# A graph kernel's first group of the tail: x1 turned before the third fold, first logarithm and fold in halves, more blanks, degrees read two steps earlier

## The chip, the cores and the metric

The kernel runs on one core of one Trainium2 chip. The metric is the device time of one execution in microseconds; the median of several runs is compared. The engines are called PE (TensorE, matrix multiplication), ACT (ScalarE), DVE (VectorE), POOL (GpSimd) and SP (SyncE, which issues transfers).

## What is computed

Two graph layers with a residual and a layer norm each, over 64 graphs of 128 nodes and 64 features:

```
h   = ssp(rbf(adj) @ W1 + b1); w = ssp(h @ W2 + b2)          # for every pair of nodes
x   = layernorm(x + sum_j x[i] * w[i, j])
deg = adj.sum(-1); L = eye - deg**-0.5 * adj * deg**-0.5     # Laplacian
res = sum_k T_k(L) @ x @ weight[k] + bias                    # Chebyshev, four orders
x   = layernorm(x + res)
```

rbf has 150 centres, ssp is softplus minus log 2. adj is sparse, and the kernel works only on the non-zero entries of each row.

## The kernel before

**Stages.** Sorting brings the non-zero entries of the rows forward and packs them into UNITS = 44 steps (units) of 1024 columns. A pipeline over the steps q = 0 to 43 then computes the pair network: PE builds the arguments (args), ACT takes an exponential, PE multiplies (layer1), ACT takes an exponential and a logarithm, PE multiplies (layer2), ACT takes the last exponential (L489), and DVE multiplies the result into running products PR (L1329, fresh ones at L1327). So the sum over neighbours is a product, whose logarithm is taken once at the end. While this runs, PE also fills in the degree columns: a pair of matmuls of a graph's LT with a column of ones gives one of the 64 degree columns in PM. DEG_PARTS says which graphs belong to the first and the second part (0 to 35, 36 to 63), DEG_STEPS over which steps each part is spread (the second over steps 34 to 42), DEG_TAKEN in which step of DVE's loop the part is read by `degrees` (seven small instructions, L1163 to L1169; the second part in step 43, ahead of the last product). At the end of step 43 PE turns the roots, finishes the layers and runs eight blanks (matmuls on zeros whose result nobody reads).

**The tail.** It works by groups of 8 graphs. For one group: ACT takes the logarithm of the products into one of two buffers LB (`logs`, L543); PE folds it (`fold`, 32 matmuls into PM); DVE adds the counts (`add_counts`, L1368); DVE or POOL multiplies by x (`times_x`, L1373, L1645); DVE centres (L1380, L1381); ACT squares (`squares1`, L566); DVE sums (`variance1`, L1386); ACT takes the root in two small instructions (`root1`, L571, L574); DVE scales to x1 (L1391, L1394); PE turns x1 (`transpose_x1`, 16 matmuls into PTPf); ACT copies it (`copy_x1t`, L551); PE multiplies the halves k of the group by the four weights (`weigh`, into Z1); ACT copies these terms (`copy_terms`, L559, 1024 elements); then three products with LT follow (`product2`, `product1`, `product0`), each with an add on DVE (L1399, L1403, L1410), and a second norm shared by POOL, ACT and DVE.

**Order.** Each engine runs its instructions strictly in the order in which they are written out, for several groups interleaved by hand, and waits on semaphores. Around the change the orders are:

- ACT: logs(0), logs(1), degree_roots (L639, L641: the logarithm of the degrees and `dinv`), squares1(0), root1(0), logs(2), squares1(1), copy_x1t(0), root1(1), copy_terms(0), copy_terms(1), logs(3), squares1(2), copy_x1t(1), root1(2), logs(4), and the loop over groups.
- PE: fold(0), flag_sum, 4 blanks, fold(1), 9 blanks, fold(2), 2 blanks, transpose_x1(0), 3 blanks, weigh of both halves of group 0, 4 blanks, and the loop, which begins with product2(0), transpose_x1(1), fold(3).
- DVE: a wait for both instructions of degree_roots, then add_counts(0), read_flag, times_x(0), centre(0), add_counts(1), variance1(0), scale1(0), centre(1), add_counts(2), variance1(1), scale1(1), centre(2), and the loop, which begins with take_s2(0), variance1(2), scale1(2), add_counts(3).
- POOL: divides the columns of LT by the degrees (L1608), for graphs from 32 on behind the second part of degrees; in the tail times_x from group 1 on.

Of the kernel before, what the change touches and what calls it, by code (L numbers as in the profile page):

```python
# [46 lines left out]
UNITS = ITEMS // OCT  # L47
# [99 lines left out]
LTB = 16  # L147
GR = 8

DEG_STEPS = [(17, 30), (34, UNITS - 1)]  # L150
DEG_TAKEN = [30, UNITS - 1]
DEG_PARTS = [(0, 36), (36, B)]


HG = GR // 2
LOGBUFS = 2
# [37 lines left out]
def build(nc, vx, at, at16, c_w, c_q, c_g, c_l, c_e, out):  # L194
# [5 lines left out]
    with ctx:  # L200
# [86 lines left out]
        s2s, xc1 = small(stf, 0), small(stf, 1)  # L287
# [58 lines left out]
        S = {n: sem(n) for n in names}  # L346


        groups = "log fold sf vx xc1 sq1 vs1 lv1 rs1 x1 xt xte p2 s2 p1 s1".split()
        pieces = "p0 xc2 xd2 xb2 sq2 vs2 lv2 rs2 fin".split()  # L350
        halves = "u uc".split()
        AGAIN = {**{n: GROUPS for n in groups}, **{n: len(PIECES) for n in pieces},
                 **{n: 2 * GROUPS for n in halves}, "out": 16 * len(PIECES), "ch": 2 * GROUPS}
        FAST = {n: 0 for n in AGAIN}
# [91 lines left out]
        def _(act):  # L446
# [89 lines left out]

            def tail(T, function, first=False):

                def logs(g):

                    if g >= LOGBUFS:
                        act.wait_ge(S["fold"], T["fold"] + g - LOGBUFS + 1)
                    nc.scalar.activation(LB[:, g % LOGBUFS, :, :].rearrange("p b m -> p m b"),  # L543
                                         PRODUCTS[:, :, GR * g:GR * g + GR], function)\
                        .then_inc(S["log"], 1)

                def copy_x1t(g):
                    act.wait_ge(S["xt"], T["xt"] + g + 1)
                    if g >= 2:
                        act.wait_ge(S["u"], T["u"] + 2 * g - 2)  # L550
                    nc.scalar.activation(x1t[:, g % 2, :, :], QT, ACT.Copy).then_inc(S["xte"], 1)  # L551

                def copy_terms(k):
                    g = k // 2
                    act.wait_ge(S["u"], T["u"] + k + 1)
                    if g >= len(US):
                        act.wait_ge(S["xc2"], T["xc2"] + g - len(US) + 1)
                    half = US[g % len(US)][:, HG * (k % 2):HG * (k % 2) + HG, :, :]
                    nc.scalar.activation(half.rearrange("p (s k) w c -> p s k (w c)", k=2), QU, ACT.Copy)\  # L559
                        .then_inc(S["uc"], 1)  # L560

                def squares1(g):
                    act.wait_ge(S["xc1"], T["xc1"] + g + 1)
                    if g >= 1:
                        act.wait_ge(S["vs1"], T["vs1"] + g)
                    nc.scalar.activation(sq1, xc1, ACT.Square).then_inc(S["sq1"], 1)  # L566

                def root(n, k, graphs, ready, logs_done, done):

                    act.wait_ge(S[ready], T[ready] + n + 1)  # L570
                    nc.scalar.activation(lnv[:, k, graphs], vs[:, k, graphs], ACT.Ln, bias=epsc[:, :], scale=1.0 / F)\  # L571
                        .then_inc(S[logs_done], 1)
                    act.wait_ge(S[logs_done], T[logs_done] + n + 1)
                    nc.scalar.activation(rs[:, k, graphs], lnv[:, k, graphs], ACT.Exp, scale=-0.5).then_inc(S[done], 1)  # L574

                def root1(g):
                    if g >= 1:
                        act.wait_ge(S["x1"], T["x1"] + g)
                    root(g, 0, slice(0, GR), "vs1", "lv1", "rs1")

                def root2(n):
                    if n >= 1:
                        act.wait_ge(S["fin"], T["fin"] + n)
                    root(n, 1, slice(*PIECES[n][1:]), "vs2", "lv2", "rs2")

                def squares2(n):
                    g, lo, hi = PIECES[n]
                    act.wait_ge(S["xb2"], T["xb2"] + n + 1)
                    if g >= 1 and lo == 0:
                        act.wait_ge(S["vs2"], T["vs2"] + n)  # L590
                    nc.scalar.activation(sq2[:, lo:hi, :], xc2s[:, g % 2, lo:hi, :], ACT.Square).then_inc(S["sq2"], 1)

                for g in range(2):
                    logs(g)
                if first:
                    degree_roots()
                squares1(0)
                root1(0)
                logs(2)
                squares1(1)  # L600
                copy_x1t(0)
                root1(1)
                copy_terms(0)
                copy_terms(1)
                logs(3)
                squares1(2)
                copy_x1t(1)
                root1(2)
                logs(4)
                for g in range(GROUPS):  # L610
                    if first and g == GROUPS - 1:
                        act.wait_ge(S["s_fl"], 1)
                        verdict.append(act.value_load(flag[0:1, 0:1]))
                    if g >= 2:
                        root2(g - 2)
                    if g + 1 < GROUPS:
                        copy_terms(2 * g + 2)
                    if g + 3 < GROUPS:
                        squares1(g + 3)
                    if g + 3 < GROUPS:  # L620
                        root1(g + 3)
                    if g + 1 < GROUPS:
                        copy_terms(2 * g + 3)
                    if g + 5 < GROUPS:
                        logs(g + 5)
                    if g >= 1:
                        squares2(g - 1)
                    if g + 2 < GROUPS:
                        copy_x1t(g + 2)
                root2(GROUPS - 2)  # L630
                squares2(GROUPS - 1)
                root2(GROUPS - 1)
                squares2(GROUPS)
                root2(GROUPS)
# [27 lines left out]
        def _(pe):  # L662
# [3 lines left out]
            def keep_awake(n, bank=Z2):  # L666

                for _ in range(n):
                    mm(bank[:, 0:512], blank[:, 0:128], blank[:, :])
# [189 lines left out]
            def tail(T, first=False):  # L859

                def fold(g):

                    pe.wait_ge(S["log"], T["log"] + g + 1)
                    if g >= 1:
                        pe.wait_ge(S["sf"], T["sf"] + g)
                    for b in range(GR):
                        for half in (slice(0, 64), slice(64, 128)):
                            last = mm(QF[half, b, :], LB[:, g % LOGBUFS, b, half], twice)
                    last.then_inc(S["fold"], 1)
# [12 lines left out]
                def weigh(k, s):  # L882

                    g, pairs = k // 2, HG // 2
                    if s == 0:
                        pe.wait_ge(S["xte"], T["xte"] + g + 1)
                        if k >= 1:
                            pe.wait_ge(S["uc"], T["uc"] + k)
                    for a in range(2):
                        rows = slice(64 * a, 64 * a + 64)  # L890
                        last = mm(QU[:, s, a, :], x1t[rows, g % 2, pairs * (k % 2) + s, :],
                                  wu[rows, :, :].rearrange("p w c -> p (w c)"))
                    if s == pairs - 1:
                        last.then_inc(S["u"], 1)

                def products(o, g, what, lo=0, hi=GR):

                    for b in range(lo, hi):
                        for half in (slice(0, 64), slice(64, 128)):
                            last = mm(o[half, b, :], LT[:, GR * g + b, half], what[:, b, :])  # L900
                    return last

                def product2(g):
                    pe.wait_ge(S["uc"], T["uc"] + 2 * g + 2)
                    pe.wait_ge(S["s_lts"], 2 * g + 2)
                    if g >= 1:
                        pe.wait_ge(S["s2"], T["s2"] + g)
                    products(P2, g, US[g % len(US)][:, :, 3, :]).then_inc(S["p2"], 1)

                def product1(g):  # L910
                    pe.wait_ge(S["s2"], T["s2"] + g + 1)
# [11 lines left out]
                def awake(n):  # L923
                    if first:
                        keep_awake(n, Z2[:, 512:1024])

                fold(0)
                if first:
                    flag_sum()
                awake(4)  # L930
                fold(1)
                awake(9)
                fold(2)
                awake(2)
                transpose_x1(0)
                awake(3)
                if first:
                    pe.wait_ge(S["s_wl2"], 1)
                for k in range(2):
                    for s in range(2):  # L940
                        weigh(k, s)
                awake(4)
                if first:
                    pe.wait_ge(S["s_fl"], 1)
                for g in range(GROUPS):
# [26 lines left out]
                product0(GROUPS - 1)  # L972
                product0(GROUPS)

            keep_awake(8, Z1)
            tail(FAST, first=True)

            with pe.If(verdict[0] != 0):
# [816 lines left out]
```

## Time and profile before

| | us |
|---|---|
| median of three runs | 306.22 (305.95 to 306.6) |
| profiled execution, device time | 307.99 |
| its span in the profile | 306.2 |
| PE busy | 259.2 (85%) |
| ACT busy | 224.1 (73%) |
| DVE busy | 201.7 (66%) |
| POOL busy | 164.3 (54%) |

Busy shares are averages over stages with different limits. A timeline row shows the start and the length of a group of instructions on one engine and, in brackets, how long the engine stood idle before it and what ended the wait. The granted clock of PE is a share of its full 2.4 GHz; 0.50 is the lower level, 1.2 GHz.

### The profile page before, as it was taken

How to read it: one execution, taken by the hardware profiler on the slowest of the kernel's cores; microseconds unless marked ns; L12 is line 12 of the kernel's file. 1: busy time of each engine (PE TensorE's matmuls, PEld its weight loads, DVE VectorE, ACT ScalarE, POOL GpSimd, SP SyncE). 2: the span in 40 equal slices, each digit the busy share in tenths (PEclk: the TensorE clock that was granted, in tenths of full speed). 3: DMA queues.
4: the chain of work that ended last, by engine and by line, in shares of the span. 5: the costliest groups of instructions: out<-in, count | busy, mean ns of one | idle time of the engine just before them, and what ended most of it. 6: DMA issues, size and time to landing. Idle time of an engine off the chain costs nothing.

```text
span 306.2 us, 6845 instructions
## 1 busy us (share of the span) xinstructions
PE 259.2 (85%) x2535; PEld 119.5 (39%) x2542; DVE 201.7 (66%) x592; ACT 224.1 (73%) x273; POOL 164.3 (54%) x219
## 2 busy tenths in 40 slices
PE   6998878797978999999969999986786787797970
PEld 3762212221212333333113333324455676675750
DVE  4809778759997287255485699876646666783354
ACT  3348949487999999999996999955576777444522
POOL 6224768786878767771069920000304657887541
PEclk9569979597999999999997999996999999999996
DMA  6600578956693371297310000000000001111113
GB/s 219 211 2 26 150 83 124 82 116 93 116 93 97 96 149 20 54 153 56 92 49 2 0 2 0 1 3 0 3 0 2 2 2 36 36 36 36 37 40 74
DMA packets 24746, 18.35 MB, mean 60 GB/s; under 512 B 19814, under 2 KB 21302, under 8 KB 24710
## 3 DMA queue, kind: packets, MB, share of 16 engines
q1 hardware_dynamic: 21430, 11.35, 19.9%
q0 software_dynamic: 2928, 6.00, 11.4%
q10 hardware_dynamic: 352, 0.53, 0.5%
q8 instruction: 22, 0.36, 0.5%
q14 instruction: 14, 0.11, 0.2%
HBM read 13.76 MB, written 2.10 MB: 52 GB/s over the span
## 4 chain that ended last, share of the span: by engine, by line
PE 38%; POOL 24%; issue 12%; ACT 11%; DVE 11%; DMA 3%; ACTq 0%; POOLq 0%; DVEq 0%
PE Z L664 29%; POOL V L1600 12%; PE PM L664 8%; ACT V L543 3%; DVE PR L1329 2%; POOL junk L1645 2%; POOL SRT L1661 2%; POOL LT L1608 2%; ACT h L483 2%; DMA V<-in_vx,idx 1%; ACT t L479 1%; DMA V<-in_vx 1%; DVE junk L1368 1%; DVE vs L1386 1%; POOL SRT L1653 1%
## 5 line engine op out<-in xcount | busy, mean ns | idle before, releaser
L1600 POOL DMA_INDIRECT V<-in_vx,idx x61 | 62.5, 1024 | 26.7 <-issue 17.2
L1329 DVE SCALAR_TENSOR_TENSOR PR<-y,PR 128x128 f32<-128x128 f32 (+5 forms) x83 | 52.3, 639 | 31.7 <-ACT y L489 30.4
L664 PE MATMUL Z<-e,cw 64*64 64x512 f32 x352 | 51.5, 658 | 1.2 <-ACT t L479 1.2
L489 ACT ACTIVATE y<-Z 128x1024 f32<-128x1024 f32 x44 | 45.4, 1032 | 9.7 <-PE Z L664 9.7
L473 ACT ACTIVATE e<-Z 128x1024 f32<-128x1024 f32 x44 | 45.1, 1025 | 9.8 <-PE Z L664 9.8
L664 PE MATMUL Z<-h,cw 64*64 64x512 f32 x352 | 50.0, 639 | 0.0
L479 ACT ACTIVATE t<-Z 128x1024 f32<-128x1024 f32 x44 | 45.4, 1032 | 4.9 <-PE Z L664 4.8
L483 ACT ACTIVATE h<-t 128x1024 f32<-128x1024 f32 x44 | 46.8, 1063 | 0.1
L1645 POOL TENSOR_TENSOR junk<-junk,X 128x512 f32<-128x512 f32 x7 | 8.9, 1272 | 61.9 <-DVE junk L1368 61.9
L664 PE MATMUL Z<-PT,cq 99*128 99x512 bf16 x88 | 28.1, 402 | 6.5 <-DVE PT L1077 6.3
L1053 DVE MAX8 SRT<-V 128x8 f32<-128x128 f32 x93 | 21.6, 276 | 13.0 <-DMA V<-in_vx,idx 12.9
L664 PE MATMUL Z<-wu,h 64*128 64x256 f32 x128 | 18.2, 400 | 11.8 <-ACT h L551 7.4
L664 PE MATMUL Z<-ones,b2rows 65*128 65x512 bf16 x88 | 27.9, 401 | 0.0
L664 PEld LDWEIGHTS PM<-onec,LT 128*128 128x128 f32 x128 | 15.9, 191 | 18.8 <-issue 17.0
L1608 POOL TENSOR_TENSOR LT<-LT,rdeg 128x512 f32<-128x512 f32 x16 | 20.3, 1288 | 0.0
L664 PEld LDWEIGHTS Z<-ones,b2rows 65*128 65x128 bf16 x88 | 5.2, 99 | 36.9 <-issue 25.3
L371 POOL COPY D<-SRT 128x4 f32<-128x4 f32 (+12 forms) x31 | 6.4, 249 | 24.6 <-DVE SRT L1053 24.6
L664 PE MATMUL Z<-blank 128*128 128x512 bf16 x56 | 16.8, 427 | 2.5 <-issue 1.3
L664 PE MATMUL PM<-onec,LT 128*128 128x1 f32 x128 | 17.8, 254 | 0.9 <-DVE rid L1122 0.9
L543 ACT ACTIVATE V<-PR 128x1024 f32<-128x1024 f32 x8 | 15.8, 2002 | 2.3 <-DVE PR L1329 2.3
L664 PEld LDWEIGHTS Z<-wu,h 64*128 64x128 f32 x128 | 11.7, 186 | 14.9 <-ACT h L551 8.1
L664 PEld LDWEIGHTS Z<-h,cw 64*64 64x64 f32 x352 | 9.4, 136 | 19.9 <-issue 18.2
(201 smaller groups left out, 414.2 us busy)
## 6 DMA issues: line engine op xcount, KB each, us to landing
LT<-in_at SPq DMA_DIRECT2D x8, 512.0 KB, 5.2
PR<-in_at SPq DMA_DIRECT2D x8, 256.0 KB, 5.4
X<-V SPq DMA_DIRECT2D x122, 16.0 KB
out_y<-X SPq DMA_DIRECT2D x7, 256.0 KB, 2.6
V<-in_vx,idx POOLq DMA_INDIRECT x61, 5.3
cw<-in_c_w ACTq DMA_DIRECT2D x1, 417.5 KB, 3.8
cq<-in_c_q SPq DMA_DIRECT2D x1, 288.0 KB, 4.5
cl<-in_c_l SPq DMA_DIRECT2D x1, 288.0 KB, 3.0
```

The lines of the kernel that those rows point to most:

```text
L371: last = eng.tensor_copy(D[:, at:at + n * live, :].rearrange("p (n t) s -> p n t s", n=n), sorted_slots(tile, live, 2 * lev, 2 * lev + 2 * ...
L473: nc.scalar.activation(e[:, k, :], Z0[:, :], ACT.Exp).then_inc(S["s_e"], 1)
L479: nc.scalar.activation(t[:, :], Z1[:, :], ACT.Exp).then_inc(S["s_t"], 1)
L483: nc.scalar.activation(h[:, k, :], t[:, :], ACT.Ln, bias=1.0).then_inc(S["s_h"], 1)
L489: nc.scalar.activation(y[:, k, :], z[:, :], ACT.Exp).then_inc(S["s_y"], 1)
L543: nc.scalar.activation(LB[:, g % LOGBUFS, :, :].rearrange("p b m -> p m b"), PRODUCTS[:, :, GR * g:GR * g + GR], function)\
L664: return nc.tensor.matmul(o, w, r, start=start, stop=stop)
L1053: V_.max(sorted_slots(a, 1, 8 * k, 8 * k + 8)[:, 0, :], V[:, a, 0:N]).then_inc(S["s_mx"], 1)
L1329: ins = V_.scalar_tensor_tensor(dst, src, 1.0, dst, ALU.add, ALU.mult)
L1600: G.indirect_dma_start(V[:, a, :], None, vx_r, bass.IndirectOffsetOnAxis(ap=idx[:, a - FIX:a - FIX + 1], axis=0))\
L1608: G.tensor_tensor(LT[:, b:b + 4, :], LT[:, b:b + 4, :], rdeg[:, b:b + 4].unsqueeze(2).broadcast_to([128, 4, N]), ALU.mult)\
L1645: G.tensor_tensor(v, v, X[:, GR * g:GR * g + GR, :], ALU.mult).then_inc(S["vx"], 1)
```

## The change

Five edits, all in the orders described above:

1. The second part of the degree columns is spread over steps 34 to 40 instead of 34 to 42, and DVE reads it in step 41 instead of 43.
2. The blanks between the pair network and the tail go from 8 to 14; in the tail, 4 become 3 behind fold(0), 9 become 12 behind fold(1), 2 ahead of the turn and 4 behind the weighing are dropped.
3. The logarithm of group 0 is taken in two halves of four graphs. The semaphore `log` counts halves, and fold(0) waits for each half by itself.
4. On PE transpose_x1(0) and weigh(0, 0), weigh(0, 1) come ahead of fold(2), and the weighing of the second half comes behind it. On ACT copy_x1t(0) comes ahead of squares1(1).
5. product2 waits for the two halves of the terms one after the other instead of for both at its start.

```
-DEG_STEPS = [(17, 30), (34, UNITS - 1)]
-DEG_TAKEN = [30, UNITS - 1]
+DEG_STEPS = [(17, 30), (34, UNITS - 3)]
+DEG_TAKEN = [30, UNITS - 3]
...
-                def logs(g):
+                def logs(g, lo=0, hi=GR):
...
-                    nc.scalar.activation(LB[:, g % LOGBUFS, :, :].rearrange("p b m -> p m b"),
-                                         PRODUCTS[:, :, GR * g:GR * g + GR], function)\
-                        .then_inc(S["log"], 1)
+                    nc.scalar.activation(LB[:, g % LOGBUFS, lo:hi, :].rearrange("p b m -> p m b"),
+                                         PRODUCTS[:, :, GR * g + lo:GR * g + hi], function)\
+                        .then_inc(S["log"], (hi - lo) // HG)
...
-                for g in range(2):
-                    logs(g)
+                logs(0, 0, HG)
+                logs(0, HG, GR)
+                logs(1)
                 if first:
                     degree_roots()
                 squares1(0)
                 root1(0)
                 logs(2)
+                copy_x1t(0)
                 squares1(1)
-                copy_x1t(0)
                 root1(1)
...
                 def fold(g):
-                    pe.wait_ge(S["log"], T["log"] + g + 1)
+                    pe.wait_ge(S["log"], T["log"] + 2 * g + (1 if g == 0 else 2))
...
                     for b in range(GR):
+                        if g == 0 and b == HG:
+                            pe.wait_ge(S["log"], T["log"] + 2)
...
                 def product2(g):
-                    pe.wait_ge(S["uc"], T["uc"] + 2 * g + 2)
...
-                    products(P2, g, US[g % len(US)][:, :, 3, :]).then_inc(S["p2"], 1)
+                    for n in range(2):
+                        pe.wait_ge(S["uc"], T["uc"] + 2 * g + n + 1)
+                        last = products(P2, g, US[g % len(US)][:, :, 3, :], HG * n, HG * n + HG)
+                    last.then_inc(S["p2"], 1)
...
-                awake(4)
+                awake(3)
                 fold(1)
-                awake(9)
-                fold(2)
-                awake(2)
+                awake(12)
                 transpose_x1(0)
                 awake(3)
                 if first:
                     pe.wait_ge(S["s_wl2"], 1)
-                for k in range(2):
-                    for s in range(2):
-                        weigh(k, s)
-                awake(4)
+                weigh(0, 0)
+                weigh(0, 1)
+                fold(2)
+                weigh(1, 0)
+                weigh(1, 1)
...
-            keep_awake(8, Z1)
+            keep_awake(14, Z1)
             tail(FAST, first=True)
```

## Rows read from the trace of the kernel before

**Rows 1.** The page, chain of work that ended last, shares by engine.

```profile
PE 38%; POOL 24%; issue 12%; ACT 11%; DVE 11%; DMA 3%; ACTq 0%; POOLq 0%; DVEq 0%
```

**Rows 2.** Timeline of PE, steps 40 to 43: start, us, what, count, idle before.

```profile
188.62 0.83 PE L664 MATMUL PM<-onec,LT 128*128 128x1 f32 x6
189.31 0.59 PE L664 MATMUL Z<-PT,cq 99*128 99x512 bf16 x2
...
196.20 1.05 PE L664 MATMUL PM<-onec,LT 128*128 128x1 f32 x8
197.18 1.09 PE L664 MATMUL Z<-e,cw 64*64 64x512 f32 x8
```

**Rows 3.** Timeline of ACT, end of the pair network.

```profile
195.31 1.02 ACT L479 ACTIVATE t<-Z 128x1024 f32<-128x1024 f32 x1
...
203.92 1.02 ACT L489 ACTIVATE y<-Z 128x1024 f32<-128x1024 f32 x1 [1.14 <-PE Z L664]
```

**Rows 4.** Timeline of DVE, steps 41 to 43.

```profile
200.95 0.82 DVE L1329 SCALAR_TENSOR_TENSOR PR<-y,PR 128x640 f32<-128x640 f32 x1 [2.27 <-ACT y L489]
...
204.61 0.18 DVE L1163 TENSOR_SCALAR pos<-PM 128x28 f32<-128x28 f32 x1
...
206.02 1.22 DVE L1329 SCALAR_TENSOR_TENSOR PR<-y,PR 128x1024 f32<-128x1024 f32 x1
```

**Rows 5.** Timeline of ACT, first group of the tail.

```profile
207.28 3.77 ACT L543 ACTIVATE V<-PR 128x1024 f32<-128x1024 f32 x2 [2.34 <-DVE PR L1329]
...
214.37 0.63 ACT L566 ACTIVATE t<-PT 128x512 f32<-128x512 f32 x1 [2.98 <-DVE PT L1381]
...
216.94 1.95 ACT L543 ACTIVATE V<-PR 128x1024 f32<-128x1024 f32 x1
...
223.61 1.02 ACT L559 ACTIVATE e<-Z 128x1024 f32<-128x1024 f32 x1 [0.89 <-PE Z L664]
...
226.87 2.05 ACT L543 ACTIVATE V<-PR 128x1024 f32<-128x1024 f32 x1
```

**Rows 6.** Timeline of DVE, first group of the tail.

```profile
211.48 0.69 DVE L1368 TENSOR_TENSOR junk<-PM,C 128x512 f32<-128x512 f32 x1 [2.64 <-ACT dinv L641]
...
215.17 0.69 DVE L1368 TENSOR_TENSOR junk<-PM,C 128x512 f32<-128x512 f32 x1 [0.83 <-PE PM L664]
215.78 0.67 DVE L1386 TENSOR_REDUCE vs<-t 128x8 f32<-128x512 f32 x1
...
217.35 0.69 DVE L1394 TENSOR_TENSOR h<-PT,rsq 128x512 f32<-128x512 f32 x1
...
220.75 0.68 DVE L1386 TENSOR_REDUCE vs<-t 128x8 f32<-128x512 f32 x1
```

**Rows 7.** Timeline of PE, first group of the tail.

```profile
218.94 1.15 PE L664 MATMUL PM<-cw,V 128*64 128x64 f32 x32 [1.55 <-ACT V L543]
...
220.56 1.09 PE L664 MATMUL PTPf<-V,h 128*64 128x128 f32 x16
...
222.44 1.13 PE L664 MATMUL Z<-wu,h 64*128 64x256 f32 x8
224.78 1.14 PE L664 MATMUL Z<-wu,h 64*128 64x256 f32 x8 [1.20 <-ACT e L559]
225.85 1.04 PE L664 MATMUL Z<-blank 128*128 128x512 bf16 x4
```

**Rows 8.** Stretches: length, busy PE, PEld, DVE, ACT, POOL, granted clock, DMA, GB/s.

```profile
158.76:160.71 1.95, 0.01 (x1) 0.01 (x1) 1.95 (x9) 1.95 (x3) 1.81 (x5) 1.00 0.00 0
160.71:164.33 3.62, 3.62 (x18) 1.17 (x19) 2.94 (x6) 1.82 (x2) 2.90 (x1) 0.53 0.00 0
205.68:209.30 3.62, 0.01 (x1) 0.00 (x1) 3.06 (x6) 2.02 (x2) 0.00 (x0) 0.92 0.00 0
209.30:211.28 1.98, 1.98 (x34) 1.86 (x34) 0.00 (x0) 1.95 (x3) 0.00 (x0) 0.50 0.00 0
231.20:233.56 2.36, 0.00 (x1) 0.03 (x1) 1.03 (x2) 2.21 (x2) 1.25 (x2) 1.00 0.00 0
```

More of the change, by code:

```diff
@@ L346, in build @@
         S = {n: sem(n) for n in names}
-        groups = "log fold sf vx xc1 sq1 vs1 lv1 rs1 x1 xt xte p2 s2 p1 s1".split()
+        groups = "fold sf vx xc1 sq1 vs1 lv1 rs1 x1 xt xte p2 s2 p1 s1".split()
         pieces = "p0 xc2 xd2 xb2 sq2 vs2 lv2 rs2 fin".split()
-        halves = "u uc".split()
+        halves = "u uc log".split()
         AGAIN = {**{n: GROUPS for n in groups}, **{n: len(PIECES) for n in pieces},
```

## Prediction

> **What bounds the kernel now.** Read the chain of waits on the page first: PE has the largest share, but POOL, ACT and DVE follow [rows 1], so no single engine sets the time; every stage must be read by itself. Then read the three timelines around the change, in order of time. I write T0 for the moment at which ACT starts the first logarithm of the tail (L543), 207.28 us [rows 5].
>
> Steps 34 to 42: PE, by the degree columns. In a step that carries three of them the six column matmuls are followed by the next arguments 0.69 us later, and nothing on PE waits [rows 2]; so a column costs 0.69 / 3 = 0.23 us of an engine without slack. Step 42 carries four and lasts 0.98 us before the first layer of step 43 can start [rows 2].
>
> Steps 42 and 43: the last exponential of layer 2 ends at 203.92 + 1.02 = 204.94, but the last product of DVE starts only at 206.02: the seven small instructions of the degrees, begun at 204.61, lie between [rows 3, 4]. That is 206.02 - 204.98 = 1.04 us with a 0.04 hand-over, on the path, while the same engine stood idle for 2.27 us in front of the product of step 41 [rows 4].
>
> First group of the tail: the first add of DVE starts at 211.48 and its wait ended with `dinv`, not with the fold [rows 6]: the two full logarithms and then the two instructions of degree_roots on ACT. Later the next add waited 0.83 us for the second fold, which ran on a slow clock: a fold takes 1.98 us at granted clock 0.50 (the 1.2 GHz level) against 1.15 us later [rows 6, 7, 8]. From logs(3) at 226.87 on, T0 + 19.59 [rows 5], neither the waits nor the order of the loop over groups are touched, so I take the change in time to be the shift of that instruction.
>
> **Part 1, the degree columns and their reading.** The 28 columns move from nine steps (eight of three, one of four) into seven steps of four. Seven steps get one column each: 7 x 0.23 = +1.61 us on PE up to the first layer of step 41. Upper bound: the fourth column at 0.98 - 0.69 = 0.29 us gives 2.03; lower bound 0, if waits that the records do not show swallow it. I take 1.61, since six column matmuls followed by arguments are the nearest row. Behind it, steps 41 and 42 carry nothing. The chain then is ACT's: its last first-layer exponential before the end ran 195.31 to 196.33 without idle time [rows 3], moves with PE by 1.61, and releases the first layer of step 43 at 196.33 + 1.61 + 0.07 = 198.01, where before the columns of step 42 held it until 197.18 [rows 2]: +0.83. The work from there to the last exponential is unchanged, so that one ends at 204.94 + 0.83 = 205.77.
>
> The degrees (206.02 - 204.61 = 1.41 us on DVE [rows 4]) go to the hole in front of the product of step 41. It is 2.27 us long [rows 4]; its front edge (step 40) moves by at most 1.61, its back edge by 0.83, which leaves 1.49: the reading is hidden, by 0.08 us only. If the cover is gone, the product of step 41 is late by what sticks out, and the last product has about 0.3 us of room behind it (its engine is free 204.61 - 200.95 = 3.66 us behind the product of step 41, so at 205.4). The input is ready, as the columns end in step 40. No DMA moves; POOL needs the second part only for graphs from 32 on, much later. The last product then starts at 205.77 + 0.04 = 205.81 against 206.02: **T0 moves by -0.21 us** (bounds of the column price: -1.82 to +0.21).
>
> **Part 2, blanks 8 to 14.** They cover PE until about 208, instead of the idle 3.62 us of now in which the clock fell [rows 8]. The first fold then runs at full clock. By itself this is worth nothing: the first add waits for `dinv`.
>
> **Part 3, halves of the first logarithm and fold.** Nobody reads the early half to advantage: degree_roots stays behind all three logarithms, and DVE's tail stays behind degree_roots. The cost is one more instruction on ACT. No row shows such a half. Nearest: 512 elements take 0.63 us, 1024 take 1.02 [rows 5], so two halves cost 1.26 - 1.02 = 0.24 more at most, and they overlap at their ends; I take 0.20. Bounds: 0 (exactly half each) and +1.95 (each half as long as a whole, since both walk the same 128 rows of the buffer, four values wide instead of eight [rows 5]). The Trainium skill, SBUF — State Buffer, Door 1: The DMA port swizzle, states that SBUF has 16-byte lines and that accesses are slowed by each crossing to a new one; four float values are one such line, so by it a half reads half the lines and stays near the lower bound, and the sum would be 0.20 us less. No run so far shows it.
>
> **Part 4, x1 turned ahead of the third fold.** Worked from T0, each step by two rows. The first add starts at 4.20 + 0.20 = 4.40. To the squares 2.89 (211.48 to 214.37): 7.29 [rows 5, 6]. The second fold is no longer late: it may start after the first add (0.69 us [rows 6]), at 5.13, and even at the slow 1.98 us ends by 7.1, before DVE is free for the second add. So the first variance starts when its squares end: 7.29 + 0.63 + 0.03 = 7.95 (before: 8.50). Variance to x1 1.57 (215.78 to 217.35): 9.52 [rows 6]; x1 is written in 0.69 + 0.05: the turn starts at 10.26, behind the blanks. Turn to weigh 1.88 (220.56 to 222.44): 12.14, three microseconds earlier than now (15.16) [rows 7]. That is the intended gain, but it isn't kept. The third fold is now queued on PE behind the weighing: 12.14 + 1.07 = 13.21 (by the spacing 224.78 to 225.85 [rows 7]), before 11.66. DVE's third add waits for that fold, and behind it on DVE, in order, stands the second variance: fold to variance 1.81 (218.94 to 220.75): 15.02, before 13.47 [rows 6, 7]. Behind the second variance stands root1(1) on ACT, and behind that copy_terms(0): variance to the next large ACT instruction 1.16 (215.78 to 216.94): 16.18, before 16.33 [rows 5, 6]. From copy_terms(0) to logs(3) 3.26 (223.61 to 226.87) [rows 5]: **19.44, before 19.59: -0.15 us.** The second product now begins on half its input and ends about 0.7 us earlier, but fold(3) behind it waits for logs(3) anyway; hidden.
>
> **Sum.** -0.21 - 0.15 = -0.36 us. The profiled execution took 307.99 us, 306.2 of them span; the median of the runs is 306.22, 1.77 below it. The difference is carried to the median: 306.22 - 0.36 = **305.9 us**, no change that can be measured (0.2% is 0.61 us: faster is below 305.6, slower above 306.8).
>
> **Rivals.** (1) Columns for nothing: PE's steps 34 to 40 have slack that the records hide, as their ends are modelled. Then T0 moves by -1.82, the sum is -1.97, **304.3 us**. Against it: no idle time is shown there, and the spacing is even. (2) The clock falls in the new hole on PE: the third fold ends at 13.21 + 1.15 = 14.36, and weigh(1) waits for copy_terms(0) until 16.18 + 1.17 = 17.35: 2.99 us with nothing to do, where 1.20 us lie now [rows 7]. Idle 1.95 us at 158.76 was followed by clock 0.53; idle 2.36 us at 231.20 was not [rows 8]. If it falls before weigh(1), its 1.14 us becomes 1.14 x 1.98 / 1.15 = 1.96, +0.82; the half product, the turn and fold(3) behind it (0.58 + 1.07 + 1.15) also take 1.72 times as long, and fold(3) ends some 0.3 us too late for its add: +1.1, so 306.22 - 0.36 + 1.1 = **307.0 us**, slower. It decides from the moment of the fall: after weigh(1) it costs nearly nothing. The Trainium skill, TensorE: Matmul & The Clock Gate, What's actually happening, states that the slow clock is the default and that only activity lifts it; by that rule a longer hole is a risk, and this change makes the longest one of the tail's first group; rows 8 bear it out in one hole and not in the other. (3) The clock already falls between the halves and the second fold, as PE works less than half the time there: fold(1) then ends at 7.1 and the twelve blanks, 12 x 0.26 = 3.1 us (four took 1.04 at 225.85 [rows 7]), take up to 1.72 times as long, 5.4, to 12.5 instead of 9.4: the turn is 2.2 us late, **308.1 us** at the worst, near the forecast where the clock returns soon. (4) Each half of the logarithm costs a whole one: 1.75 more than taken, **307.6 us**.
>
> **How the numbers follow.** Forecast 0.47 (its own range 305.2 to 306.5: 0.12 of it below 305.6), columns for nothing 0.13, clock in the hole 0.20 (0.14 of it above 306.8), clock ahead of the second fold 0.13 (0.08 above), whole halves 0.07. Faster 0.12 + 0.13 = 0.25; slower 0.14 + 0.08 + 0.07 = 0.29, with 0.01 of the forecast's upper edge 0.30; same 0.45. The range leaves out part of the first rival below and of the last two above: 304.5 to 307.5.
>
> **What would show it.** Right: column steps at 4.02 us instead of 3.79; the last product 0.04 us behind the last exponential; first add still released by `dinv`, 4.4 us behind the first logarithm; weigh(0) near T0 + 12.1 and copy_terms(0) near T0 + 16.2, with variance1(1) behind add_counts(2) as the reason; logs(3) near T0 + 19.4. Wrong: column steps that stay at 3.79, a granted clock of 0.5 between 210 and 228, halves above 1.2 us, or a loop over groups that gets shorter or longer though logs(3) only shifts.

## The result, and the profile after

| | before | changed |
|---|---|---|
| median of four runs, us | 306.09 (305.34 to 306.6) | 309.25 (308.74 to 311.21) |
| profiled execution, device time | 307.99 | 309.45 |
| its span | 306.2 | 307.6 |
| ratio, 95% interval | | 1.0102 (1.0060 to 1.0144) |

The time lies 3.2 us above before, outside the range of the prediction. Two later comparisons of the same two kernels with more runs gave 0.9969 (0.9923 to 1.0015) and 1.0020 (0.9981 to 1.0058). Ratios leave out runs more than 1.5% above the fastest of the same kernel, which in the first of these two sets was half of the changed kernel's runs, so that the 0.9969 flatters it. The larger sets do not resolve a difference, and 3.2 us is more than they bear out.

Where the two profiled executions part: the exponential of step 36 (L473) starts at 167.49 instead of 167.97, where nothing of the change has held it yet (the first fuller column step stands just ahead of it on PE, but ACT runs into it without idle time); from there T0 comes after 39.13 us instead of 39.31; from T0 to the last write of DVE it takes 97.90 instead of 95.72; the rest is 0.12 shorter. -0.48 - 0.18 + 2.18 - 0.12 = +1.4, the difference of the spans. The exponential, the add of group 7 and the last write, first before and then changed:

```profile
167.97 1.01 ACT L473 ACTIVATE e<-Z 128x1024 f32<-128x1024 f32 x1
...
267.90 0.68 DVE L1368 TENSOR_TENSOR junk<-PM,C 128x512 f32<-128x512 f32 x1
...
303.00 0.43 DVE L1438 TENSOR_TENSOR X<-SRT,rs 128x256 f32<-128x256 f32 x1 [0.66 <-ACT rs L574]
```

```profile
167.49 1.02 ACT L473 ACTIVATE e<-Z 128x1024 f32<-128x1024 f32 x1
...
268.10 0.68 DVE L1372 TENSOR_TENSOR junk<-PM,C 128x512 f32<-128x512 f32 x1
...
304.52 0.43 DVE L1442 TENSOR_TENSOR X<-SRT,rs 128x256 f32<-128x256 f32 x1 [0.66 <-ACT rs L574]
```

Timeline of PE, changed kernel (start, us, what, count, idle before):

```profile
189.47 1.05 PE L665 MATMUL PM<-onec,LT 128*128 128x1 f32 x8
190.38 0.59 PE L665 MATMUL Z<-PT,cq 99*128 99x512 bf16 x2
...
197.56 1.09 PE L665 MATMUL Z<-e,cw 64*64 64x512 f32 x8 [0.89 <-ACT t L479]
...
218.62 1.13 PE L665 MATMUL Z<-wu,h 64*128 64x256 f32 x8
219.68 1.15 PE L665 MATMUL PM<-cw,V 128*64 128x64 f32 x32
223.85 2.08 PE L665 MATMUL Z<-wu,h 64*128 64x256 f32 x8 [3.02 <-ACT e L559]
225.86 2.31 PE L665 MATMUL Z<-e,LT 128*64 128x64 f32 x32
227.95 1.92 PE L665 MATMUL PTPf<-V,h 128*64 128x128 f32 x16
...
277.66 1.94 PE L665 MATMUL Z<-wu,h 64*128 64x256 f32 x8 [2.16 <-ACT h L551]
279.53 1.92 PE L665 MATMUL Z<-junk,LT 128*64 128x64 f32 x32
```

A column step now has four columns in 0.91 us (189.47 to 190.38), and the first layer of step 43 waits for ACT, as worked out [rows 2]. The weighing of the first half starts 3.2 us earlier from T0 than in [rows 7], and then PE stands still for 3.02 us ahead of the second half, which takes 2.08 us instead of 1.14. The same happens once more at 277.66 in the loop.

Stretches of the changed kernel (length, busy PE, PEld, DVE, ACT, POOL, granted clock, DMA, GB/s):

```profile
220.83:223.85 3.02, 0.00 (x1) 0.03 (x1) 2.16 (x5) 1.42 (x3) 1.26 (x1) 0.90 0.00 0
223.85:230.20 6.35, 6.28 (x69) 5.33 (x70) 2.73 (x4) 3.63 (x4) 0.00 (x0) 0.51 0.00 0
275.49:277.66 2.17, 0.01 (x2) 0.01 (x1) 0.51 (x1) 1.11 (x2) 0.97 (x1) 1.00 0.00 0
277.66:281.38 3.72, 3.72 (x41) 2.84 (x41) 0.78 (x2) 1.53 (x3) 2.83 (x3) 0.54 0.23 54
```

The clock falls to the 1.2 GHz level inside the first hole (0.90 as a mean, 0.51 behind it) and right behind the second. Timelines of DVE and ACT, changed kernel, against [rows 4 to 6]:

```profile
199.57 0.18 DVE L1167 TENSOR_SCALAR pos<-PM 128x28 f32<-128x28 f32 x1
...
205.36 1.22 DVE L1333 SCALAR_TENSOR_TENSOR PR<-y,PR 128x1024 f32<-128x1024 f32 x1 [0.23 <-ACT y L489]
...
210.84 0.69 DVE L1372 TENSOR_TENSOR junk<-PM,C 128x512 f32<-128x512 f32 x1 [2.66 <-ACT dinv L642]
...
220.88 0.69 DVE L1372 TENSOR_TENSOR junk<-PM,C 128x512 f32<-128x512 f32 x1 [2.69 <-PE PM L665]
221.49 0.67 DVE L1390 TENSOR_REDUCE vs<-t 128x8 f32<-128x512 f32 x1
```

```profile
206.62 3.79 ACT L543 ACTIVATE V<-PR 128x512 f32<-128x512 f32 x3 [1.29 <-DVE PR L1333]
...
222.71 1.01 ACT L559 ACTIVATE e<-Z 128x1024 f32<-128x1024 f32 x1
...
226.89 2.01 ACT L543 ACTIVATE V<-PR 128x1024 f32<-128x1024 f32 x1
```

The degrees are read in the hole, the last product is released by the last exponential, the first add is still released by `dinv`, and the third add waits 2.69 us for the third fold with the second variance behind it.

### The profile page after: what moved, and what is told of

Same layout as the page of the kernel before. It is cut to its first block, busy times and chain, and to the rows that moved or that the text cites. A ratio compares the mean times of both kernels' runs of the same rounds, so it can differ in the third digit from the quotient of the medians.

```text
span 307.6 us, 6861 instructions
## 1 busy us (share of the span) xinstructions
PE 262.6 (85%) x2544; PEld 120.8 (39%) x2544; DVE 201.9 (66%) x592; ACT 224.1 (73%) x274; POOL 164.1 (53%) x219
## 4 chain that ended last, share of the span: by engine, by line
PE 45%; DVE 20%; ACT 13%; POOL 10%; issue 9%; DMA 2%; ACTq 0%; DVEq 0%; POOLq 0%
PE Z L665 36%; PE PM L665 7%; DVE PR L1333 4%; ACT V L543 3%; DVE SRT L1057 2%; ACT h L483 2%; ACT y L489 2%; ACT t L479 2%; POOL junk L1649 2%; POOL LT L1612 2%; POOL SRT L1665 2%; DVE junk L1372 2%; PE PTPf L665 1%; POOL V L1604 1%; PE PTPf L788 1%
## 5 line engine op out<-in xcount | busy, mean ns | idle before, releaser
L473 ACT ACTIVATE e<-Z 128x1024 f32<-128x1024 f32 x44 | 45.2, 1027 | 9.8 <-PE Z L665 9.8
L665 PE MATMUL Z<-PT,cq 99*128 99x512 bf16 x88 | 28.8, 411 | 6.6 <-DVE PT L1081 6.4
L665 PE MATMUL Z<-wu,h 64*128 64x256 f32 x128 | 19.9, 432 | 14.6 <-ACT h L551 9.1
L665 PEld LDWEIGHTS Z<-wu,h 64*128 64x128 f32 x128 | 12.5, 200 | 17.6 <-ACT h L551 9.8
L665 PE MATMUL Z<-blank 128*128 128x512 bf16 x65 | 18.0, 413 | 1.2 <-DVE blank L1031 1.2
L665 PEld LDWEIGHTS Z<-e,cw 64*64 64x64 f32 x352 | 9.8, 139 | 21.6 <-issue 21.5
```

The lines of the kernel that those rows point to most:

```text
L473: nc.scalar.activation(e[:, k, :], Z0[:, :], ACT.Exp).then_inc(S["s_e"], 1)
L665: return nc.tensor.matmul(o, w, r, start=start, stop=stop)
```

## The experiments

The points of the first group are given from T0, as differences of starts in the timelines. "Last add" is the add of group 7 (L1368, in the changed kernel L1372), "last write" the last instruction of DVE (L1438, L1442). Each kernel was also timed beside the kernel before.

### before_again: the kernel before, once more

> The kernel before, unchanged, for a second profile of it. Theory A (the profiled execution of before was an unlucky one, about 1.8 us above the timed runs): this profile has a span near 304.3 us, with the missing time either ahead of step 35 or in the first group of the tail. Theory B (the profile of before is typical and the timed runs differ in something outside the span): span near 306.2 us again.

Span 305.3; T0 39.32 us behind the exponential of step 36, logs(3) at T0 + 20.31, last write at T0 + 95.87; ratio 0.9975 (0.9938 to 1.0011). Theory A is not borne out in its number. But the first group of before varies by itself: here the second fold ran at full clock (second add 7.18, before 7.89), while the turn took 1.98 us at the slow one and put logs(3) 0.72 later. The chain of the prediction rests on one such case.

### degrees_alone: edit 1

```
-DEG_STEPS = [(17, 30), (34, UNITS - 1)]
-DEG_TAKEN = [30, UNITS - 1]
+DEG_STEPS = [(17, 30), (34, UNITS - 3)]
+DEG_TAKEN = [30, UNITS - 3]
```

> Before with edit 1 alone: second part of the degree columns over steps 34 to 40, read in step 41. By the prediction's sum: column steps 4.0 us instead of 3.79, the last product 0.2 us earlier from step 35 on, the rest as before: 0.2 us faster. If the whole loss of 3.2 us lies in the fuller steps, this one shows it: 3 us slower.

T0 39.12 us behind the exponential of step 36: 0.19 to 0.20 earlier than in the two profiles of before, forecast 0.21. The fuller steps do not carry the loss. Ratio 0.9961 (0.9918 to 1.0004). logs(3) stands at T0 + 18.88: the second fold was early enough for the second add to start at 7.17, and the clock happened to be up through the turn and the weighing. Timeline of DVE:

```profile
205.23 1.23 DVE L1329 SCALAR_TENSOR_TENSOR PR<-y,PR 128x1024 f32<-128x1024 f32 x1 [0.21 <-ACT y L489]
...
210.69 0.69 DVE L1368 TENSOR_TENSOR junk<-PM,C 128x512 f32<-128x512 f32 x1 [2.65 <-ACT dinv L641]
```

### order_alone: edit 4

```
 (before; on ACT copy_x1t(0) ahead of squares1(1); on PE:)
-                fold(2)
-                awake(2)
                 transpose_x1(0)
...
-                for k in range(2):
-                    for s in range(2):
-                        weigh(k, s)
-                awake(4)
+                weigh(0, 0)
+                weigh(0, 1)
+                fold(2)
+                weigh(1, 0)
+                weigh(1, 1)
```

> Before with edit 4 alone: x1 turned and half of it weighed ahead of the third fold, the copy of x1 ahead of the squares; logarithms, degrees and the other blanks as before. Clock theory: a hole of about 3 us on PE ahead of weigh(1), in which the clock falls in most runs: 1 to 3 us slower than before. If the order is harmless by itself: within 0.3 us of before.

Stretches, as above:

```profile
219.70:222.77 3.07, 0.05 (x3) 0.04 (x1) 2.17 (x5) 1.42 (x3) 1.26 (x1) 1.00 0.00 0
222.77:225.06 2.29, 1.13 (x9) 0.76 (x9) 1.34 (x2) 1.12 (x2) 0.00 (x0) 0.93 0.00 0
225.06:228.33 3.27, 3.27 (x49) 3.27 (x51) 1.25 (x2) 2.21 (x2) 0.00 (x0) 0.53 0.00 0
```

The hole is there, 3.02 us, with the order alone. The clock fell behind weigh(1): logs(3) at T0 + 19.30, but the product and the turn behind it were slow. Without edit 5 the product waits for both halves, and it started at T0 + 19.50 against 18.30 in changed_third below, where the clock also fell behind weigh(1), some 0.9 us earlier. The fourth add came at 24.86 against 23.99; last write T0 + 96.30. Ratio 1.0032 (0.9984 to 1.0080): too wide to tell either expectation from the other.

### changed_again and changed_third: the changed kernel, twice more

> The changed kernel, unchanged, for a second profile and for a ratio from more runs. Clock theory: the hole of 3.0 us ahead of weigh(1) is there again; the clock falls in it or within weigh(1) or right behind it, so T0 to logs(3) lies between 19.3 and 20.3 us, and the time is 0 to 1.2% above before. If instead the loss were fixed work, T0 to logs(3) is 20.3 us every time and the time 1.0% above before.

> The changed kernel, a third look. Clock theory: the fall in the hole is decided by where it comes in time, which differs between executions; so T0 to logs(3) is 20.3 us if the clock is down at weigh(1), as in the two looks so far, and 19.3 us if not. If the hole brings the fall every time, it is 20.3 us a third time.

| from T0, us | before | forecast | changed | changed_again | changed_third |
|---|---|---|---|---|---|
| first add | 4.20 | 4.40 | 4.22 | 4.22 | 4.22 |
| first variance | 8.50 | 7.95 | 7.79 | 7.80 | 7.79 |
| turn of x1 | 13.28 | 10.26 | 10.11 | 10.12 | 10.11 |
| weigh, first half | 15.16 | 12.14 | 12.00 | 12.00 | 11.99 |
| second variance | 13.47 | 15.02 | 14.87 | 14.87 | 14.86 |
| copy_terms(0) | 16.33 | 16.18 | 16.09 | 16.09 | 16.08 |
| logs(3) | 19.59 | 19.44 | 20.27 | 20.28 | 19.32 |
| last add | 60.62 | 60.47 | 61.48 | 61.49 | 60.30 |
| last write | 95.72 | 95.57 | 97.90 | 97.89 | 95.41 |

(The last two of the forecast are before less its 0.15.) Timelines of PE, ACT and DVE and stretches of changed_third:

```profile
224.17 1.13 PE L665 MATMUL Z<-wu,h 64*128 64x256 f32 x8 [3.02 <-ACT e L559]
225.24 2.31 PE L665 MATMUL Z<-e,LT 128*64 128x64 f32 x32
```

```profile
206.94 3.79 ACT L543 ACTIVATE V<-PR 128x512 f32<-128x512 f32 x3 [1.29 <-DVE PR L1333]
...
226.26 2.00 ACT L543 ACTIVATE V<-PR 128x1024 f32<-128x1024 f32 x1
```

```profile
267.24 0.68 DVE L1372 TENSOR_TENSOR junk<-PM,C 128x512 f32<-128x512 f32 x1
...
302.35 0.42 DVE L1442 TENSOR_TENSOR X<-SRT,rs 128x256 f32<-128x256 f32 x1 [0.66 <-ACT rs L574]
```

```profile
221.13:224.15 3.02, 0.02 (x2) 0.01 (x1) 2.15 (x5) 1.42 (x3) 1.26 (x1) 1.00 0.00 0
224.15:225.25 1.10, 1.08 (x10) 0.77 (x10) 1.06 (x2) 0.00 (x0) 0.00 (x0) 0.99 0.00 0
225.25:228.00 2.75, 2.69 (x42) 2.50 (x42) 0.72 (x2) 2.66 (x2) 0.00 (x0) 0.50 0.00 0
```

The same kernel with the same hole: here the clock fell just behind weigh(1), and logs(3) and all behind it came as forecast. Where it fell ahead of weigh(1), the last add was 61.48 - 60.30 = 1.18 us later, and a second fall in the loop added 36.42 - 35.11 = 1.31 between last add and last write. Together they make 97.90 - 95.41 = 2.49 us. Ratios as in the first section.

### hole_filled and hole_filled_again: blanks in the hole

```
 (changed)
                 fold(2)
+                awake(12)
                 weigh(1, 0)
```

> The changed kernel with twelve blanks behind the third fold, in the hole ahead of the weighing of the second half. Clock theory: the granted clock stays at 1.00 through that hole, weigh(1) takes 1.13 us instead of 2.08, logs(3) comes about 0.9 us earlier, and the time falls by 1 to 2 us against the changed kernel. Rival (the order of the chain itself costs the time, the clock is beside the point): no change, within 0.3 us.

> The kernel with the hole filled by twelve blanks, once more on the same chip as the changed kernel. Clock theory: T0 to logs(3) is 19.34 us whenever looked at, and the time is 0.5 to 2 us below that of the changed kernel, near or below before. Rival: no difference from the changed kernel beyond 0.3 us.

Timeline of PE and the stretch of the hole, hole_filled:

```profile
217.11 1.15 PE L665 MATMUL PM<-cw,V 128*64 128x64 f32 x32
218.19 2.76 PE L665 MATMUL Z<-blank 128*128 128x512 bf16 x12
221.28 1.13 PE L665 MATMUL Z<-wu,h 64*128 64x256 f32 x8 [0.33 <-ACT e L559]
...
230.03 1.93 PE L665 MATMUL Z<-wu,h 64*128 64x256 f32 x8 [2.37 <-ACT y L559]
```

```profile
218.20:221.30 3.10, 2.77 (x17) 1.13 (x14) 2.19 (x5) 1.42 (x3) 1.27 (x1) 1.00 0.00 0
```

In both profiles weigh(1) takes 1.13 us and logs(3) stands at T0 + 19.34; last write at T0 + 95.04 and 96.63. The clock still falls later in the loop of both. Ratios to before 0.9936 (0.9897 to 0.9975) and 0.9980 (0.9942 to 1.0019). The expected gain in the time over the changed kernel does not show: timed on the same chip, that one had 0.9969 (0.9923 to 1.0015) beside the 0.9980. The rival, that the chain and not the clock costs the 0.95 us, falls. With the clock up, the chain of the changed order is 0.25 us shorter than the recorded one of before, no more.

### old_order: edit 4 undone, the rest kept

```
 (changed; on ACT copy_x1t(0) behind squares1(1) again; on PE:)
-                awake(12)
+                awake(9)
+                fold(2)
+                awake(2)
                 transpose_x1(0)
...
-                weigh(0, 0)
-                weigh(0, 1)
-                fold(2)
-                weigh(1, 0)
-                weigh(1, 1)
+                for k in range(2):
+                    for s in range(2):
+                        weigh(k, s)
+                awake(4)
```

> The changed kernel with edit 4 undone (the third fold ahead of the turn of x1 again, with the blanks of before around them); halves, degrees and the 14 and 3 blanks stay. By the sum of the prediction: the first add at T0 + 4.2, the third fold no longer behind the weighing, variance1(1) near T0 + 12.8, copy_terms(0) held by the turn, near T0 + 15.6, logs(3) near T0 + 18.9 as with the degrees alone, where the second fold also ran at full clock: 0.45 us earlier than with the new order and the hole filled, and about 1.5 us below the changed kernel. If the new order helps by itself: slower than with the hole filled.

logs(3) at T0 + 18.90, second variance at 12.78, copy_terms(0) at 15.65: all as expected, and 0.44 us earlier than with the new order and the hole filled. So up to logs(3), at full clock, the new order is a loss. Last write T0 + 95.91 with three falls in the loop, so that it doesn't tell the two orders apart; ratio 1.0014 (0.9977 to 1.0052): the expected gain in the time doesn't show.

### roots_early: degree_roots ahead of the last product

```
 (hole_filled; ACT)
-                if first:
-                    degree_roots()
...
+            degree_roots()
             act.wait_ge(S["s_p"], UNITS)
             tail(FAST, ACT.Ln, first=True)
```

> The hole-filled kernel with degree_roots moved ahead of ACT's wait for the last product, so that the first add no longer waits for it. If that wait is what hides the halves: the first add starts at about T0 + 2.75 instead of 4.2, every later point of the first group 1.4 us earlier, logs(3) near T0 + 17.9, and the time 1.4 us below the hole-filled kernel. If the halves are held by something else: first add at T0 + 4.2 still.

Timelines of ACT and DVE:

```profile
207.48 0.25 ACT L638 ACTIVATE lnd<-deg 128x64 f32<-128x64 f32 x1
207.76 0.26 ACT L640 ACTIVATE dinv<-lnd 128x64 f32<-128x64 f32 x1
208.87 3.82 ACT L543 ACTIVATE V<-PR 128x512 f32<-128x512 f32 x3 [0.86 <-DVE PR L1333]
```

```profile
211.78 0.69 DVE L1372 TENSOR_TENSOR junk<-PM,C 128x512 f32<-128x512 f32 x1 [1.35 <-PE PM L664]
```

The two instructions fit into idle time of ACT, and the first add is now released by the fold, at T0 + 2.91 instead of 4.22; logs(3) at 18.02 instead of 19.34. This is where the halves were lost: they shorten a wait that `dinv` ends. How much of the 1.31 us needs the halves, no run separates. Last write T0 + 94.77 with two falls in the loop; ratio 0.9979 (0.9935 to 1.0023), which does not resolve a gain of 1.3 us.

### loop_filled: blanks in the loop too

```
 (hole_filled; PE, in the loop over groups)
+                    if first:
+                        awake({1: 5, 2: 2, 3: 8, 4: 8, 5: 8}.get(g, 0))
                     if terms:
                         weigh(terms, 0)
```

> The hole-filled kernel with further blanks on PE inside the loop over groups, behind the second product of groups 1 to 5 (5, 2, 8, 8 and 8 of them), where PE waits up to 2.3 us for the copy of x1. If the late falls of the clock (60 to 72 us behind T0) come from these holes: no slow group of matmuls is left between T0 + 40 and the end, last add to last write takes 35.1 us or less, and T0 to the last write is near 95.0 us or below, against 95.0 and 96.6 with the first hole alone filled. If they come from elsewhere or the blanks push the loop: slow groups remain, or T0 to the last write is 96 us or more.

Stretches of loop_filled:

```profile
202.00:240.00 38.00, 30.58 (x435) 19.70 (x427) 23.42 (x43) 23.01 (x30) 9.96 (x8) 1.00 0.01 2
240.00:300.00 60.00, 52.15 (x958) 38.87 (x954) 35.79 (x57) 30.77 (x57) 37.97 (x33) 0.99 0.15 34
```

No slow group is left. Last write T0 + 95.43, the value of changed_third, which had no fall behind the first group either: the blanks remove the falls and shorten nothing beyond that. Ratio 0.9997 (0.9965 to 1.0029).

hole_filled ended at 95.04 in spite of two falls, and its trace shows where time came back. Rows of DVE's scaling to x1 and of a multiplication on POOL, one group ahead of its second fall (at T0 + 60.3) and behind it:

```profile
261.40 0.69 DVE L1399 TENSOR_TENSOR h<-PT,rsq 128x512 f32<-128x512 f32 x1
...
271.16 1.71 DVE L1399 TENSOR_TENSOR h<-PT,rsq 128x512 f32<-128x512 f32 x1
```

```profile
261.43 1.79 POOL L1666 TENSOR_TENSOR SRT<-SRT,cl 128x512 f32<-128x512 f32 x1
...
271.06 1.26 POOL L1666 TENSOR_TENSOR SRT<-SRT,cl 128x512 f32<-128x512 f32 x1
```

A slow product on PE held back the add in front of DVE's scaling by 0.86 us, so that POOL started first, by 0.10 us. Its multiplication then took 1.26 us instead of 1.79 and DVE's scaling 1.71 instead of 0.69; ACT's next square waits for POOL, and the last add to the last write took 34.56 us instead of 35.10. The same stands in before_again behind its fall at T0 + 52.9 (POOL 1.27 instead of 1.80, and 9.12 us between the last two adds instead of the 9.65 of before). So a fall in the loop can also give half a microsecond back.

### early_roots_old_order: edit 4 undone, early roots, blanks in the loop

```
 (old_order with both edits of roots_early and loop_filled)
```

> A version meant to beat both: the changed kernel with edit 4 undone, degree_roots ahead of ACT's wait for the last product, and the blanks in the loop. By the sums so far: first add at T0 + 2.9, logs(3) near T0 + 17.6 (18.9 less 1.3), T0 to the last write near 93 to 94 us, 2 us below before from T0 on, plus 0.2 us in T0 itself. If the loop and not the first group sets the end: T0 to the last write stays at 95 us.

Timeline of PE:

```profile
228.20 1.14 PE L664 MATMUL Z<-wu,h 64*128 64x256 f32 x8 [2.37 <-ACT y L559]
229.27 1.80 PE L664 MATMUL Z<-PT,LT 128*64 128x64 f32 x32
230.85 1.93 PE L664 MATMUL PTPf<-V,h 128*64 128x128 f32 x16
```

logs(3) at T0 + 17.56 as expected; last write at T0 + 94.47, short of the expected 93 to 94, 1.3 us ahead of before and 0.94 ahead of the changed order with no fall in the loop. A hole of 2.37 us that no blank covers was still followed by a fall, and logs(3) to the last add took 41.79 us, against 40.99 in loop_filled. Ratio 0.9995 (0.9956 to 1.0035): in the time it does not beat before by an amount that can be measured.

## Why the prediction was wrong

**The columns and the degrees: right.** T0 by -0.21 forecast, -0.18 to -0.20 measured from the exponential of step 36, with column steps of 4.01 us and the last product behind the last exponential. The rival of columns for nothing is out.

**The halves: right in their use, mis-sized in price.** No gain, because `dinv` ends the wait; three logarithms took 3.79 us together where two took 3.77 [rows 5], so the price was 0.02 and not 0.20. The rule on 16-byte lines, by which a half would stay near the lower bound of its price, points the right way (the Trainium skill, SBUF — State Buffer, Door 1: The DMA port swizzle); no run here shows that the lines are the reason.

**The turn ahead of the third fold: right in its mechanism.** The gain on the first weighing is there (12.00) and is lost as described: the third fold behind it, the second variance behind the third add, copy_terms(0) behind that. Every point up to copy_terms(0) lies within 0.2 us of the forecast, and so does logs(3) in changed_third, at 19.32.

**The clock: the rival's mechanism and price were right, its chance was too low.** The hole is 3.02 us (2.99 forecast). Where the clock fell ahead of weigh(1), that took 0.95 us more (0.82 forecast) and the last add came 1.18 later (1.1 forecast). I gave it 0.20; it came ahead of weigh(1) in two of three profiled executions of the changed kernel, and in none of the four profiles with blanks in the same hole (hole_filled, hole_filled_again, roots_early, loop_filled). That the slow clock is the default which activity lifts (the Trainium skill, TensorE: Matmul & The Clock Gate, What's actually happening) agrees with the clock staying up over those blanks. The other rival of the clock, a fall ahead of the second fold, is out in these profiles: that fold took 1.15 us in all three of the changed kernel.

**The step that failed is the sum.** First, it took the loop behind logs(3) as a fixed length. With the clock up it has one: logs(3) to the last add is 41.03 us in before, 40.98 in changed_third and 40.99 in loop_filled, and the last add to the last write 35.10 to 35.11. (That edit 5 also changes the waits of the second product in the loop, which the prediction overlooked, is worth nothing there.) But the clock doesn't stay up: a fall at T0 + 71 cost 1.31 us in the recorded profile, and falls between T0 + 50 and T0 + 72 stand in most of the others, before_again among them, some of which gave time back instead. The profile on which I worked had none there, and I had no term for it. Both falls together are the 2.49 us by which the recorded execution differs from changed_third; without them the changed kernel stands at 95.41 against 95.72 from T0 on, -0.31 with -0.18 in T0: -0.5, where -0.36 was forecast.

Second, "the difference is carried to the median" was no safe step. The profiled execution of before lay 1.90 us above the median of its runs, that of the changed kernel 0.20 above: 1.46 between the profiled executions and 1.70 from this make the 3.16. The start of the exponential of step 36, with the same code ahead of it but for that one fuller step, lay between 164.84 and 170.24 in twelve of the thirteen profiles and at 184.09 in old_order. A median of four runs can differ by about a microsecond for that alone, and the range had to hold it. The later sets speak for scatter as the main part of the 1.70: the runs behind their ratios have medians of 306.56 to 307.03 us for before (25 to 29 runs each), so that its four runs of 306.09 lay low, and 306.05 (6 runs) and 308.31 (12 runs) for the changed kernel, whose 309.25 lay high. Whether more frequent falls in the runs without a profile, or another chip, had a part in it stays open.

## What to carry to other kernels

Before an order is changed to start something earlier, follow each engine's own queue to the instruction that the loop really waits for: here three microseconds on PE vanished behind one add on DVE, and a shorter logarithm behind a wait that only two small instructions of ACT ended. Count the idle time that a new order leaves on PE, fill it, and price the slow clock behind every hole, also behind those that stood in the kernel before. Where the scatter of the executions is larger than the edit, compare stretches between two points of the trace that the edit encloses, and let the range of the total hold the scatter.

## What the runs showed of the hardware that I had not expected

The clock's fall isn't settled by the length of a hole alone. The same 3.02 us brought it inside the hole (changed, changed_again) or just behind it, 1.1 us into the next work (changed_third), and in the loop of some executions it came inside a hole of 1.84 to 2.37 us or up to 1.6 us behind it, while 2.36 us left it up in before [rows 8]. A logarithm of 1024 elements split into two of 512 cost 0.02 us together, though a plain instruction of 512 took 0.63 against 1.02 for 1024 [rows 5]. And two instructions of DVE and POOL that start within 0.1 us of one another took 0.69 and 1.79 us when DVE's was first, 1.71 and 1.26 when POOL's was (hole_filled).
